# A fused graph layer: both banks of a convolution product taken in one VectorE step, mixing sums moved to VectorE, and the last group's gate preparation rearranged

## The diff under test

Four parts:

- The four PSUM banks become two tensors of two banks each, and VectorE takes both banks of a leaf with one operation, once both products are ready. The semaphore rises by two.
- The mixing sums at p 11 and 20 are one VectorE operation for both banks instead of two. The two GpSimd operations of `pool_mix` become one VectorE operation, `dve_mix`, issued behind the difference and the low part that follow the mix on VectorE.
- In the last group the message bound (a row through DRAM and back to all partitions) is sent by GpSimd's queue instead of SyncE's.
- In the last group the gate scales are computed at p 8 instead of 7, the first weights scaled at p 9 instead of 8, the input weights at p 11 and 13 instead of 9 and 10, the biases made at p 14 instead of 11.

```diff
@@ -251,7 +251,8 @@
         ln = [sb(f"ln{i}", [P, 2, NB]) for i in range(2)]
         turn = [ctx.enter_context(nc.psum_tensor(f"turn{i}", [P, NB, P], F32)) for i in range(KD)]
         c1p = [ctx.enter_context(nc.psum_tensor(f"c1p{i}", [P, E, PHASES], F32)) for i in range(KD)]
-        kp = [ctx.enter_context(nc.psum_tensor(f"kp{i}", [P, G, E], F32)) for i in range(KRING)]
+        kpair = [ctx.enter_context(nc.psum_tensor(f"kpair{i}", [P, KD, G, E], F32)) for i in range(KRING // KD)]
+        kp = [kpair[i // KD][:, i % KD, :, :] for i in range(KRING)]
         x_in = [sem(f"x_in{i}") for i in range(2)]
         first_x_in = [sem(f"first_x_in{i}") for i in range(G)]
         loading, aggregating = sem("loading"), sem("aggregating")
@@ -533,49 +534,44 @@
             if p in COMMON:
                 return
             v = nc.vector
-            fin_of = lambda k, ob: 16 * g + 2 * k + ob + 1
-            for ob in range(KD):
-                dve.wait_ge(prod_ready, 2 * leaf + ob + 1)
-                wait(dve, vector_took, taken_by_vector(leaf, ob) - 2)
-                one = bank(leaf, ob)
-                both = one.unsqueeze(1).broadcast_to([P, 2, N])
-                half = p % 3 - 1
-                if p // 3 in (0, 3, 6):
-                    dve.wait_ge(scalar_took, taken_by_scalar(leaf - p % 3, ob))
-                    if p == 1:
-                        wait(dve, low_mixed, 4 * g)
-                    if p in (19, 20):
-                        dve.wait_ge(fin_ready, fin_of(2 + half, ob))
-                    v.tensor_tensor(acc[:, ob, half, :], one, fin[:, ob, 0, :], ALU.add).then_inc(vector_took, 1)
-                elif p == 3:
-                    wait(dve, fin_ready, fin_of(5 - 8, ob) if g else 0)
-                    v.tensor_tensor(top[:, ob, :, :], both, acc[:, ob, :, :], ALU.add).then_inc(vector_took, 1)
-                elif p == 6:
-                    wait(dve, fin_ready, fin_of(7 - 8, ob) if g else 0)
-                    v.tensor_tensor(low[:, ob, :, :], both, acc[:, ob, :, :], ALU.add).then_inc(vector_took, 1)
+            fin_done = lambda k: 16 * g + 2 * k + KD
+            dve.wait_ge(prod_ready, 2 * leaf + KD)
+            wait(dve, vector_took, taken_by_vector(leaf, 0) - 1)
+            one = kpair[leaf % 2][:, :, :, :].rearrange("p o g r -> p o (g r)")
+            both = one.unsqueeze(2).broadcast_to([P, KD, 2, N])
+            half = p % 3 - 1
+            if p // 3 in (0, 3, 6):
+                dve.wait_ge(scalar_took, taken_by_scalar(leaf - p % 3, KD - 1))
+                if p in (19, 20):
+                    dve.wait_ge(fin_ready, fin_done(2 + half))
+                v.tensor_tensor(acc[:, :, half, :], one, fin[:, :, 0, :], ALU.add).then_inc(vector_took, KD)
+            elif p == 3:
+                wait(dve, fin_ready, fin_done(5 - 8) if g else 0)
+                v.tensor_tensor(top[:, :, :, :], both, acc[:, :, :, :], ALU.add).then_inc(vector_took, KD)
+            elif p == 6:
+                wait(dve, fin_ready, fin_done(7 - 8) if g else 0)
+                v.tensor_tensor(low[:, :, :, :], both, acc[:, :, :, :], ALU.add).then_inc(vector_took, KD)
+            else:
+                to = {1: top, 2: low, 4: fin, 5: acc, 7: top, 8: low}[p // 3]
+                if p in (12, 21):
+                    dve.wait_ge(mixed, 2 * g + (1 if p == 12 else 2))
+                if p in (15, 24):
+                    dve.wait_ge(low_mixed, 2 * g + (1 if p == 15 else 2))
+                if p % 3 == 0:
+                    v.tensor_tensor(to[:, :, :, :], both, to[:, :, :, :], ALU.add).then_inc(vector_took, KD)
                 else:
-                    to = {1: top, 2: low, 4: fin, 5: acc, 7: top, 8: low}[p // 3]
-                    if p in (12, 21):
-                        dve.wait_ge(mixed, 4 * g + (0 if p == 12 else 2) + ob + 1)
-                    if p in (15, 24):
-                        dve.wait_ge(low_mixed, 4 * g + (0 if p == 15 else 2) + ob + 1)
-                    if p % 3 == 0:
-                        v.tensor_tensor(to[:, ob, :, :], both, to[:, ob, :, :], ALU.add).then_inc(vector_took, 1)
-                    else:
-                        v.tensor_tensor(to[:, ob, half, :], one, to[:, ob, half, :], ALU.add).then_inc(vector_took, 1)
+                    v.tensor_tensor(to[:, :, half, :], one, to[:, :, half, :], ALU.add).then_inc(vector_took, KD)
             if p in (11, 20):
-                for ob in range(KD):
-                    dve.wait_ge(vector_took, taken_by_vector(leaf, ob))
-                    to = fin if p == 11 else top
-                    v.tensor_tensor(to[:, ob, :, :], top[:, ob, :, :], acc[:, ob, :, :], ALU.add).then_inc(mixed, 1)
-
-        def pool_mix(pool, leaf):
+                dve.wait_ge(vector_took, taken_by_vector(leaf, KD - 1))
+                to = fin if p == 11 else top
+                v.tensor_tensor(to[:, :, :, :], top[:, :, :, :], acc[:, :, :, :], ALU.add).then_inc(mixed, 1)
+
+        def dve_mix(dve, leaf):
 
             g, p = divmod(leaf, NLEAF)
-            for ob in range(KD):
-                pool.wait_ge(mixed, 4 * g + (0 if p == 11 else 2) + ob + 1)
-                to = acc if p == 11 else low
-                nc.gpsimd.tensor_tensor(to[:, ob, :, :], low[:, ob, :, :], acc[:, ob, :, :], ALU.add).then_inc(low_mixed, 1)
+            dve.wait_ge(mixed, 2 * g + (1 if p == 11 else 2))
+            to = acc if p == 11 else low
+            nc.vector.tensor_tensor(to[:, :, :, :], low[:, :, :, :], acc[:, :, :, :], ALU.add).then_inc(low_mixed, 1)
 
         def act_finish(act, leaf):
 
@@ -785,13 +781,6 @@
                 for r in S_ROWS:
                     sp.dma_start(raw_s[r:r + 3, :], io["w_se"]).then_inc(s_in, 16)
 
-            def message_bound():
-                with nc.allow_non_contiguous_dma(reason="a vector is turned into a row"):
-                    sp.wait_ge(wm_ready, 1)
-                    sp.dma_start(bounds[1, :].rearrange("(k p) -> p k", p=P), wmax[:, NHH:NHH + KD]).then_inc(wm_out, 16)
-                    sp.wait_ge(wm_out, 16)
-                    sp.dma_start(wm_all[:, :], bounds[1, :].partition_broadcast(P)).then_inc(wm_in, 16)
-
             for leaf in range(NALL):
                 g, p = divmod(leaf, NLEAF)
                 if leaf + 2 < NLEAF:
@@ -802,8 +791,6 @@
                     sp_load(sp, j)
                 if g == LAST and p == 3:
                     gate_loads()
-                if g == LAST and p == 6:
-                    message_bound()
                 if g == LAST and p == 15:
                     sp.wait_ge(tap_rest, NLEAF)
                     sp.dma_start(shared["first"]["h_next"][:, :, :], paired(h_scratch, 0)).then_inc(shared["h_in"], 16)
@@ -811,6 +798,15 @@
 
         @block.gpsimd
         def _(pool):
+            bounds = shared["bounds"]
+
+            def message_bound():
+                with nc.allow_non_contiguous_dma(reason="a vector is turned into a row"):
+                    pool.wait_ge(wm_ready, 1)
+                    pool.dma_start(bounds[1, :].rearrange("(k p) -> p k", p=P), wmax[:, NHH:NHH + KD]).then_inc(wm_out, 16)
+                    pool.wait_ge(wm_out, 16)
+                    pool.dma_start(wm_all[:, :], bounds[1, :].partition_broadcast(P)).then_inc(wm_in, 16)
+
             with nc.allow_non_contiguous_dma(reason="256-element vectors"):
                 for j, n in enumerate(("bn1_g", "bn1_b", "bn1_m", "bn1_v", "bn2_g", "bn2_b", "bn2_m", "bn2_v")):
                     pool.dma_start(vec[:, j, :], io[n].rearrange("(k p) -> p k", p=P)).then_inc(s["vec_in"], 16)
@@ -824,8 +820,6 @@
                     pool_pads(pool, 1, slice(G // 2, G) if p == 8 else slice(0, G // 2))
                 if 0 < g < LAST and p == 5:
                     pool_pads(pool, g + 1, slice(0, G))
-                if p in (12, 21):
-                    pool_mix(pool, leaf - 1)
                 if g == LAST and p == 4:
                     with nc.allow_non_contiguous_dma(reason="small vectors"):
                         for vector, name in ((vih, "b_ih"), (vhh, "b_hh")):
@@ -834,6 +828,8 @@
                         pool.wait_ge(s_cleared, 2)
                         for r in S_ROWS:
                             pool.dma_start(gw["s_bias"][r:r + 3, :], io["b_se"].rearrange("(p a) -> p a", a=1)).then_inc(v_in, 16)
+                if g == LAST and p == 5:
+                    message_bound()
 
         @block.scalar
         def _(act):
@@ -1136,6 +1132,8 @@
                     differences(dve, leaf + 4)
                 if leaf + 3 < NALL:
                     dve_rest(dve, leaf + 3)
+                if p in (12, 21):
+                    dve_mix(dve, leaf - 1)
                 if g == 0:
                     if p == 3:
                         convolution_scales()
@@ -1154,13 +1152,13 @@
                         gate_max()
                     if p == 6:
                         gate_input_max()
-                    if p == 7:
+                    if p == 8:
```

(8 more changed lines are left out.)

## What the kernel has to compute

```python
h = jnp.maximum(_layernorm(x), 0.0)              # x: (32, 512, 256), f32
xc = jnp.transpose(h, (0, 2, 1))
c = relu(_bn1(_conv1d(xc, conv1_w, 0)))          # one tap, 256 to 256 channels
c = _bn2(_conv1d(c, conv2_w, 8))                 # 17 taps, 256 to 256 channels
x_conv = jnp.transpose(relu(c + xc), (0, 2, 1))
s = h @ w_se.T + b_se                            # 3 columns
A = jnp.exp(-dist(s)) * adj                      # (32, 512, 512)
msg = relu(h @ w_msg.T + b_msg)
x_nmp = A @ msg
gi = concat([x_conv, x_nmp]) @ w_ih.T + b_ih     # a GRU cell
gh = h @ w_hh.T + b_hh
r, z = sigmoid(gi_r + gh_r), sigmoid(gi_z + gh_z)
n = tanh(gi_n + r * gh_n)
out = x + (1 - z) * n + z * h
```

## Where the time went without the edit

| | before |
|---|---|
| time, median of 3 runs | 1988.47 us (1987.98 to 1990.32) |
| profiled execution | 1990.47 us, span 1988.5 us |
| TensorE busy | 1906.0 us (96%) |
| VectorE busy | 1611.6 us (81%) |
| ScalarE busy | 1018.5 us (51%) |
| GpSimd busy | 326.5 us (16%) |
| differences, VectorE L446, 128x1048 and like, median | 1.248 us |
| low parts, VectorE L431, median | 1.247 us |
| one take of a bank, VectorE L565, 128x512, median | 0.684 us |
| one take of a bank into two halves, L563, 128x1024, median | 1.216 us |
| TensorE's waits from 80 to 320 us: for VectorE's split at L371 | 10.9 us in 4 |
| the same stretch: for takes at L555, L565, L563 | 3.7, 2.0 and 0.7 us |
| gate scales in the last group, VectorE L1073 to L1098 | 769.91 to 776.76 us |

### Its profile

One profiled execution on the slowest core, in us unless ns is written; L12 is line 12 of the kernel. 1 busy time (PEld: TensorE's weight loads), 2 busy tenths in 40 slices (PEclk: granted clock), 3 DMA queues, 4 the chain that ended last, 5 costly groups with the idle time before them and its releaser, 6 DMA issues.

```text
span 1988.5 us, 27693 instructions
## 1 busy us (share of the span) xinstructions
PE 1906.0 (96%) x9114; PEld 936.3 (47%) x9114; DVE 1611.6 (81%) x2206; ACT 1018.5 (51%) x1458; POOL 326.5 (16%) x241
## 2 busy tenths in 40 slices
PE   4898899999999998998999999999999999999997
PEld 4634344444444443444554545454545454545453
DVE  7689997888688868977888888888888888888885
ACT  4825564446445531345555555555555555555553
POOL 1000110011001100112222222222122222121312
PEclk9999999999999999999999999999999999999999
DMA  6224325443543363427353535263635353544441
GB/s 218 88 74 143 111 108 197 152 135 120 201 149 116 117 215 111 122 68 197 75 117 73 117 68 122 64 125 64 121 69 118 72 112 78 106 84 101 89 85 21
DMA packets 264939, 224.86 MB, mean 113 GB/s; under 512 B 142549, under 2 KB 225386, under 8 KB 264618
## 3 DMA queue, kind: packets, MB, share of 16 engines
q1 hardware_dynamic: 247210, 190.19, 38.5%
q10 hardware_dynamic: 17024, 33.56, 4.6%
q0 software_dynamic: 640, 0.28, 0.2%
HBM read 157.39 MB, written 66.59 MB: 113 GB/s over the span
## 4 chain that ended last, share of the span: by engine, by line
PE 53%; DVE 1%; ACT 0%; POOL 0%; issue 0%; POOLq 0%; DVEq 0%; ACTq 0%
PE pg L1759 37%; PE px L1810 8%; PE pu L1787 4%; PE pu L1777 2%; PE pu L1800 1%; POOL al L1428 0%; DVE ex L1663 0%; ACT ex L1511 0%; DVE mg L1651 0%; ACT ah L1516 0%; POOLq L1264 0%; ACT L1511 0%; DVE mg L1648 0%; ACT lin_right L1498 0%; ACT sf L1495 0%
## 5 line engine op out<-in xcount | busy, mean ns | idle before, releaser
L511 PE MATMUL kp<-chs,wring 128*128 128x512 f16 x1984 | 616.7, 387 | 20.4 <-DVE work_room L565 7.4
L511 PE MATMUL kp<-cls,wring 128*128 128x512 f16 x992 | 384.1, 387 | 0.0
L511 PEld LDWEIGHTS kp<-chs,wring 128*128 128x128 f16 x1984 | 191.2, 96 | 274.7 <-issue 28.5
L1428 POOL TENSOR_TENSOR al<-ex,ah 128x512 f16<-128x512 f32 x128 | 163.7, 1279 | 604.6 <-ACT ah L1516 604.6
L1759 PE MATMUL pg<-nh,y_room 128*128 128x512 f16 x768 | 259.8, 379 | 0.1
L1759 PE MATMUL pg<-ch,y_room 128*128 128x512 f16 x768 | 259.8, 379 | 0.0
L425 ACT ACTIVATE chs<-work_room 128x1048 f16<-128x1048 f32 (+1 forms) x104 | 112.0, 1077 | 247.7 <-PE kp L511 197.5
L1663 DVE SCALAR_TENSOR_TENSOR ex<-ex,mask_t 128x512 f32<-128x512 f32 x128 | 138.1, 1079 | 48.1 <-ACT ex L1511 43.9
L431 DVE TENSOR_TENSOR cls<-work_room,chs 128x1048 f16<-128x1048 f32 (+1 forms) x104 | 146.9, 1414 | 34.2 <-ACT chs L425 34.2
L1516 ACT ACTIVATE ah<-ex 128x512 f16<-128x512 f32 x128 | 80.6, 629 | 173.3 <-DVE ex L1663 173.3
L511 PEld LDWEIGHTS kp<-cls,wring 128*128 128x128 f16 x992 | 95.7, 96 | 123.1 <-issue 2.5
(11 more groups left out here) (269 smaller groups left out, 3301.1 us busy)
## 6 DMA issues: line engine op xcount, KB each, us to landing
wring<-tap_scratch SPq DMA_DIRECT2D x57, 512.0 KB, 3.6
wring<-tap_scratch SPq DMA_DIRECT2D x24, 768.0 KB, 4.3
conv_scratch<-y_room ACTq DMA_DIRECT2D x8, 2048.0 KB, 11.0
spare<-h_scratch SPq DMA_DIRECT2D x32, 512.0 KB, 5.1
spare<-in_adj SPq DMA_DIRECT2D x64, 256.0 KB, 6.2
out_t<-in_x SPq DMA_DIRECT2D x128, 128.0 KB, 3.0
xc_t<-conv_scratch SPq DMA_DIRECT2D x32, 512.0 KB, 8.8
adj_t<-in_adj SPq DMA_DIRECT2D x64, 256.0 KB, 7.1
```

Source lines behind the costliest of these rows:

```text
L511: last = nc.tensor.matmul(kp[(2 * leaf + ob) % KRING][:, :, :], w[:, t, k, ob * P:(ob + 1) * P], x[:, :, k, t:t + E], start=(i == 0), stop ...
L1428: nc.gpsimd.tensor_tensor(al[m % 2][:, :], ex[m % 2][:, :], ah[m % 2][:, :], ALU.subtract)\
```

## Timing with the edit

About level: a run takes 0.45% less time than it did.

The changed kernel takes 1980.14 us (median of 5 runs, 1979.54 to 1981.08), the kernel before 1989.16 us beside it (5 runs): ratio 0.9955, 95% interval 0.9941 to 0.9970. It is faster by 9.0 us. The profiled execution took 1979.80 us with a span of 1977.8 us.

The account below looks back on a forecast made before the run. TensorE was taken to bound the convolution, so only VectorE work that makes it wait counts, in the first and last groups. 4.5 + 3.4 + 1.5 - 0.6 = about 9 us, so 1979.5 us; range 1972 to 1986 us.

Parts of the forecast that it names:

- GpSimd's mix costs VectorE more than the work itself: First group: each GpSimd mix costs VectorE about 4.3 us, its own operation about 2.3; two mixes save about 4 us.
- The first group gives 4.5 us: First group, VectorE the bottleneck: VectorE sheds about 5.5 us, of which TensorE gets back about 4.5.
- Joining the takes saves 1.5 us in the first group and costs 0.6 us at the way out: First group: some 0.06 us saved per leaf, 24 leaves, 1.5 us; at the end, 0.6 us more before the gate stage.
- The feared way to a slower kernel: First group: joined takes can't start on the first bank; 0.6 us in 24 leaves, 14 us, ending at 1994; slower 0.05.
- The way into the gate stage costs 0.6 us: End of the convolution: the joined take starts after both products, 0.6 us more before the gate stage.
- The last group gives 4.9 us: Middle of the last group: 3.4 us back from TensorE's wait, and 1.5 from a clock that fell to 0.90.
- The wait behind the gate scales: Last group: TensorE's 5.4 us wait shrinks to about 2 us against a three-tap product of about 7.8 us.
- The queue of the message bound counts nothing: Last group: no TensorE wait seen on the message bound's queue, so its move to GpSimd counts zero.
- The two groups between count nothing: Groups between the first and last: no idle TensorE, so nothing is counted there.

## Afterwards

### Why the total came out as forecast, and two of its terms did not

The change makes the kernel 9.0 us faster (1989.16 to 1980.14 us), and 9 us was forecast. The main cause is that the mixing sums left GpSimd: with that alone the kernel took 1982.66 us against 1989.05, and the first group of the convolution lasted 211.45 us instead of 218.42. The second is the spread of the gate's scaling steps, which alone gave 1984.12 us. The joined takes work against both: alone they gave 1994.14 us, and the kernel with all but them took 1976.78 us.

- **GpSimd's mix costs VectorE more than the work itself: right.** The forecast read from the trace of before that two VectorE operations beside GpSimd's 6.58 us of sums took 3.40 us instead of 1.25, and counted 2 us saved for each mix. The first group's first mix held VectorE for 8.91 us and, with the mix moved alone, for 6.86: 2.05 us less; its second 8.92 and 6.86. The Trainium skill, "SBUF — State Buffer", section "Who interferes with whom", says that a VectorE instruction with two SBUF inputs contends with a GpSimd instruction that reads SBUF, and that the order of issue decides who waits. The traces of the first group agree: an operation begun 0.17 us ahead of GpSimd kept 1.25 us, the two behind it took 3.40 and 3.37. At one mix of the last group the order in which the rows begin does not tell who waits (last section).
- **The first group gives 4.5 us: too small.** It gave 7.0 us with the mix alone and 7.2 in the whole change. With the mix alone TensorE's idle time there fell from 18.1 to 12.8 us, and its busy time from 200.3 to 198.7 us for the same 905 instructions; in the whole change it was 11.6 us idle and 199.7 busy. The 1.6 us of busy time can't be credited to the mix: two executions with the code of before in that group differ by as much (200.31 and 198.76 us). Most of the idle time that went was spent waiting for VectorE's split of the next group's inputs (10.9 us before, 6.3 with the mix alone, 4.3 in the whole change). Why it fell by 5.4 us and more, where VectorE saved 4.1, is open.
- **Joining the takes saves 1.5 us in the first group and costs 0.6 us at the way out: the step that failed.** On VectorE it saved about what was read: the rows of two neighbours overlap by some 0.08 us, two takes last 1.28 us and a joined one 1.22, and with the joined takes alone VectorE was busy 1.2 us less in that group. But the group became only 0.37 us shorter with the joined takes alone (TensorE idle 2.1 us less, but busy 1.7 us longer at a mean clock of 0.96 instead of 0.98; whether the joining causes that isn't shown), and by as much in the whole change against the kernel with all but them. The costs were left out but for one. A bank is free only when both are taken: the two-half take at p 6, 2.29 us as one operation, made TensorE wait 2.5 us instead of 1.4 in the last group, and 4.75 instead of 3.65 in the first. In sum the joined takes cost 5.1 us alone and about 3 in the changed kernel. The feared way to a slower kernel, 14 us in the first group because a joined take can't start on the first bank, didn't come true: of TensorE's waits for takes there, only that at p 6 grew by more than 0.2 us. A likely reason is that VectorE is behind in that group (152 of 160 us busy), but no run tests it.
- **The way into the gate stage costs 0.6 us: right in kind, mis-sized.** It cost 1.64 us. The forecast counted VectorE alone (0.69 us for the last take before, 1.22 for the joined one). But ScalarE, which finishes the banks, had one left after the last take (1.30 us) and now has two (2.35 us together). The gate stage itself is 0.7 to 0.9 us longer in both kernels with joined takes. That lies in its first batch, 29.2 and 29.1 us instead of 28.3, at a mean clock of 0.88 instead of 0.94; but with the gate steps alone that clock was 0.88 too and the batch took 28.5 us, so how much is due to the joined takes is open.
- **The last group gives 4.9 us: right in sum, partly by luck.** From p 0 to 18 it went from 129.28 to 124.41 us, 4.87 less. The forecast was 3.4 us of waiting and 1.5 from the clock. With the gate steps alone TensorE's idle time fell by 3.4 us, and its busy time by 2.4 for the same instructions (the mean clock from 740 to 800 us was 1.00 instead of 0.94), so 5.8 us. In the changed kernel 2.4 came from the clock too, but only 2.5 from idle time: the joined take of p 6 took 1.1 back. The wait behind the gate scales, forecast at about 2 us one leaf later (a three-tap leaf of 7.8 us was counted; its two banks were kept 4.02 us apart, so it is about 8.0), was 1.7 us with the gate steps alone and 1.3 in the changed kernel, where 5.4 had been.
- **The queue of the message bound counts nothing: nothing against it.** 1985.78 us with the gate steps and the queue moved, 1984.12 with the gate steps alone, in overlapping ranges.
- **The two groups between count nothing: right**, 388.64 us in every kernel.

So the total held by luck, because two errors met. Without the joined takes the forecast's terms come to about 8 us (4.9 for the last group, and of the 4.5 for the first the mix's share, 4 of the 5.5 us that VectorE was to shed), and that kernel gained 11.6. For the joined takes a small saving had been written, and they cost about 3 us.

Timeline of ScalarE at the end of the convolution, the kernel before; each row is the operation that writes a finished bank:

```profile
890.68 1.31 ACT L591 ACTIVATE y_room<-work_room,conv_bias,conv_scale 128x512 f32<-128x512 f32 x1 [1.36 <-DVE work_room L565]
893.38 1.30 ACT L591 ACTIVATE y_room<-work_room,conv_bias,conv_scale 128x512 f32<-128x512 f32 x1 [1.38 <-DVE work_room L565]
```

And the kernel after:

```profile
880.89 2.35 ACT L587 ACTIVATE y_room<-work_room,conv_bias,conv_scale 128x512 f32<-128x512 f32 x2 [2.99 <-DVE work_room L563]
```

Before, the first bank was finished while TensorE still computed the second; after, both stand behind the last take.

### What to carry to other kernels

Before giving GpSimd a share of VectorE's work, look at what VectorE's operations cost beside it: here 6.58 us of sums on GpSimd cost VectorE 4.3 us, and doing them itself cost 2.28. Joining two neighbouring operations on one engine saves only what their overlap leaves (1.28 us for two against 1.22 for one), while whoever waits for the first half now waits for both. Even where VectorE was behind, joining gave only 0.37 us; at the stage's end it cost 1.64. When a total comes out as forecast, the parts run alone show whether it was for the reasons given.

### What the runs showed of the hardware that was not expected

VectorE's operations beside GpSimd's sums are not slowed by a factor; the rows read as if each waited until a sum is through and then ran. In the kernel before GpSimd's two sums end at 209.61 and 212.94 us, and the two operations of 3.40 us end at 210.73 and 214.05, each 1.1 us later, about their own 1.25. With the joined takes alone it caught even a product of 128x4 elements, which else takes 0.16 us: it took 2.10 and ended at 423.78, with GpSimd's sum (423.75). The reciprocal just ahead of it, which has one input, kept 0.17 us beside the same sum.

```profile
421.47 0.17 DVE L319 RECIPROCAL r<-rt 128x4 f32<-128x4 f32 x1
421.68 2.10 DVE L320 TENSOR_TENSOR nt<-r 128x4 f32<-128x4 f32 x1
```

It can also fall on GpSimd. In the last group's first mix, with the gate steps alone, the two VectorE operations kept 1.25 us, though they began 0.96 and 2.12 us after GpSimd's first sum, and that sum took 5.59 us instead of 3.25; the second then took 2.35. In the kernel before, with the same distance (0.97 us), VectorE waited. What decides it there is open.

```profile
799.15 1.25 DVE L446 TENSOR_TENSOR work_room<-work_room 128x1048 f32<-128x1048 f32 x1
800.31 1.25 DVE L431 TENSOR_TENSOR cls<-work_room,chs 128x1048 f16<-128x1048 f32 x1
...
798.19 5.59 POOL L578 TENSOR_TENSOR work_room<-work_room 128x1024 f32<-128x1024 f32 x1 [72.15 <-DVE work_room L570]
```

A wait of some 4.5 us of TensorE near the first group's end was followed by a lower granted clock (means from 290 to 300 us: 0.74 before, 0.70 with the joined takes alone, 0.83 with the gate steps alone; these mix the two levels, 1.00 or 2.4 GHz, and 1.2 GHz). Waits of 0.98 us in the changed kernel and 2.88 us with the mix alone, at the same place, were followed by no fall (1.00).
